# Three batches of a mixture of experts through sorted pairs instead of two

## The diff under test

`ROUTED` goes from 2 to 3. The sorted list has 1,536 rows, 19 tiles and 10 pairs; one dense batch with 8 units is left. Batch 2 gets its values, norm, gate and count in blocks 26 to 29 (values and norm were in 28 and 29, its gate behind block 31). The scatter of batch 0 moves ahead of the head expansion of batch 3, that of batch 1 behind the norm power of batch 2. GpSimd loads tiles 0 to 13, the SyncE queue tiles 14 to 18; the weights of all experts come before the tiles' weights in that queue, and neither waits for the scatters. The last norm's reciprocal root goes from a power on GpSimd to a first guess and four Newton steps on VectorE. The expert table of result rows and the gates move from the attention blocks into the tile stage. The bias of the routed batches moves from the tile stage into the dense units. The list is cleared in three transfers.

```diff
-ROUTED = 2
+ROUTED = 3
+CLEAR_PARTS = 3
+NEWTON = 4
+POOL_SLOTS = 14
+PICKS = ((0, B - 3), (B - 2, B - 2), (B - 1, B - 1))
...
+TILE_AT[BLOCKS - 1].append((B - 1, VALUES_T, TILES - 2))
 for _j in range(B - 1):
     TILE_AT[LAST_BLOCK[2 * _j] + 4 + LAG].append((_j, VALUES_T, 2 * _j))
-    for _i, _job_step in ((2, (_j, VALUES_T, 2 * _j + 1)), (3, (_j, LN2_T, None)), (4, (_j, GATE, None)),
-                          (5, (_j, COUNT, None))):
+    _hurry = (2, 2, 2, 2) if _j == B - 2 else (0, 0, 0, 0)
+    for _i, _job_step in ((2 - _hurry[0], (_j, VALUES_T, 2 * _j + 1)), (3 - _hurry[1], (_j, LN2_T, None)),
+                          (4 - _hurry[2], (_j, GATE, None)), (5 - _hurry[3], (_j, COUNT, None))):
...
 # SyncE's queue, behind the attention blocks
+            for e0 in range(0, E, E // PACKED_PARTS):
+                e1 = e0 + E // PACKED_PARTS
+                sp.dma_start(packed[:, e0:e1, :], t["packed"][e0:e1].rearrange("e p f -> p e f")
+                             ).then_inc(packed_loaded, 16)
...
-            sp.wait_ge(rows_scattered, 16 * 2 * TOP * ROUTED)
             for i in range(SLOT_TILES):
...
+            sp.wait_ge(row_ready, 1)
+            sp.wait_ge(rows_scattered, 16 * 2 * TOP * ROUTED)
+            sp.wait_ge(spread[PER_BATCH - 1], 32 * B)
+            for i in range(POOL_SLOTS, SLOT_TILES):
+                row = sp.value_load(start_at[0:1, i:i + 1], min_val=0, max_val=E * TOKENS - P)
+                sp.dma_start(slot_rows(i), t["xs"][bass.ds(row, P), :]).then_inc(slots_loaded[i // 2], 16)
...
 # GpSimd
             for b in range(1, B):
+                if b == B - 1:
+                    scatter(0)
                 expand(2 * b)
...
-            for j in range(ROUTED):
+            power(B - 2)
+            for j in range(1, ROUTED):
                 scatter(j)
-            power(B - 2)
             pool.wait_ge(row_ready, 1)
             pool.wait_ge(prep_done, done_count(B - 1, ROWS_3))
             pool.wait_ge(scores_done, (B - 1) * PER_BATCH)
-            for p in range(PAIRS):
+            for p in range((POOL_SLOTS + 1) // 2):
                 load_slots(p)
-            for p in range(PAIRS):
-                pool.wait_ge(slots_loaded[p], 16 * len(pair_tiles(p)))
-            power(B - 1)
...
 # TensorE, behind the attention blocks
             j = B - 1
+            turn(BLOCKS - 1)
+            values(TILES - 1)
             turn_slots(0)
             turn_slots(1)
             slot_hidden(0)
+            tile(j, VALUES_T, TILES - 1)
             slot_hidden(1)
-            turn(BLOCKS - 1)
-            tile(j - 1, GATE, None)
-            tile(j, VALUES_T, TILES - 2)
             turn_slots(2)
             turn_slots(3)
-            values(TILES - 1)
             slot_expert(0)
             for p in range(2, PAIRS):
                 slot_hidden(p)
                 if p + 2 < PAIRS:
                     turn_slots(p + 2)
                 slot_expert(p - 1)
-                (add_bias if p % 2 else turn_gates)((p - 2) // 2)
...
             hidden(0)
             slot_expert(PAIRS - 1)
+            turn_gates(0)
             hidden(1)
...
+            for i in range(E):
+                if i + 2 < E:
+                    hidden(i + 2)
+                if i < B:
+                    add_bias(i)
                 expert(i)
...
+                if i + 1 < B:
+                    turn_gates(i + 1)
...
 # VectorE
+            def rsqrt(w):
+                x, y, h, q = var_eps2[:, 0:w], guess[:, 0:w], halved[:, 0:w], square[:, 0:w]
+                dve.wait_ge(var2_ready, B)
+                link(dve.tensor_scalar(h, x.bitcast(I32), 1, None, ALU.arith_shift_right))
+                link(dve.tensor_scalar(y.bitcast(I32), h, -1.0, float(0x5f375a00), ALU.mult, ALU.add))
+                for i in range(NEWTON):
+                    link(dve.tensor_tensor(q, y, y, ALU.mult))
+                    link(dve.scalar_tensor_tensor(out=q, in0=q, scalar=-0.5, in1=x, op0=ALU.mult, op1=ALU.mult))
+                    link(dve.scalar_tensor_tensor(out=rstd2[:, 0:w] if i == NEWTON - 1 else y, in0=q, scalar=1.5,
+                                                  in1=y, op0=ALU.add, op1=ALU.mult))
...
             for p in range(2, PAIRS):
                 if p + 2 < PAIRS:
                     slots_out(p + 2)
                 slot_experts_out(p - 1)
-                (bias_out if p % 2 else gates_out)((p - 2) // 2)
                 if p == 2:
-                    tile_out(j, VALUES_T, TILES - 1)
-                    choose(B - 2)
+                    norm2(j)
                 if p == 3:
-                    pick(B - 2, B - 2)
+                    result_rows()
...
+                if p == 7:
+                    pick(*PICKS[0])
+                if p == 8:
+                    pick(*PICKS[1])
+                if p == 9:
+                    pick(*PICKS[2])
...
+            for e in range(E):
+                if e < B:
+                    bias_out(e)
+                add_expert(e)
+                if e + 1 < B:
+                    gates_out(e + 1)
+                if e >= E - 2:
+                    combine(e - E + 2)
+            for u in range(2, 2 * ROUTED):
+                combine(u)
```

More of the change, by code:

```diff
@@ L200 @@
 PREP_FIRST = {PER_BATCH * _b for _b in range(1, B - 1)}
-VALUES_AT = {LAST_BLOCK[_u] + 1 + LAG + _u % 2: _u for _u in range(TILES - 1)}
+VALUES_AT = {LAST_BLOCK[_u] + 1 + LAG + (_u % 2 if _u < TILES - 3 else 0): _u for _u in range(TILES - 1)}
 TILE_AT = [[] for n in range(BLOCKS)]
+TILE_AT[BLOCKS - 1].append((B - 1, VALUES_T, TILES - 2))
 for _j in range(B - 1):
     TILE_AT[LAST_BLOCK[2 * _j] + 4 + LAG].append((_j, VALUES_T, 2 * _j))
-    for _i, _job_step in ((2, (_j, VALUES_T, 2 * _j + 1)), (3, (_j, LN2_T, None)), (4, (_j, GATE, None)),
-                          (5, (_j, COUNT, None))):
+    _hurry = (2, 2, 2, 2) if _j == B - 2 else (0, 0, 0, 0)
+    for _i, _job_step in ((2 - _hurry[0], (_j, VALUES_T, 2 * _j + 1)), (3 - _hurry[1], (_j, LN2_T, None)),
+                          (4 - _hurry[2], (_j, GATE, None)), (5 - _hurry[3], (_j, COUNT, None))):
         if _job_step[1] < GATE or _j < ROUTED:
             TILE_AT[LAST_BLOCK[2 * _j + 1] + 2 + LAG + _i].append(_job_step)
+HURRIED = [(B - 2, GATE, None), (B - 2, COUNT, None)]
 NORM_AT = {n: j for n in range(BLOCKS) for j, step, u in TILE_AT[n] if step == LN2_T}
-COUNTED_AT = LAST_BLOCK[2 * ROUTED - 1] + 7 + LAG
+COUNTED_AT = [n for n in range(BLOCKS) if (ROUTED - 1, COUNT, None) in TILE_AT[n]][0]
 def done_count(b, step):
@@ L237, in gates_count @@
 def gates_count(j):
-    return 1 + max(0, j - ROUTED + 1)
+    return [i for i, (j0, j1) in enumerate(PICKS) if j0 <= j <= j1][0] + 1
 def build(nc, t):
@@ L306, in build @@
         var_eps2 = sb("var_eps2", [P, 2])
+        guess = sb("guess", [P, 2])
+        halved = sb("halved", [P, 2], I32)
+        square = sb("square", [P, 2])
         rstd2 = sb("rstd2", [P, 2])
@@ L365, in slot_x_ps, with tile_bank @@
             return sc[1][:, 0, :] if p % 2 and p > 1 else prep_ps[:, (p == 1) * 2 * P:(p == 1) * 2 * P + 2 * P]
-        def gate_bank(j):
-            return sc[1][:, 2:4, :] if j < ROUTED else prep_ps[:, :].rearrange("p (g n) -> p g n", g=2)
+        gates_ps = tile_ps[0:E, 0:2 * P]
+        bias_ps = prep_ps[:, 0:2 * D]
         mix_home = q_mix[:, 0].rearrange("p a s g h r -> p (a s g h r)")
         expand_home = q_expand[:, :].rearrange("p s h a c -> p (s h a c)")
-        key_home = kT[:, 0:B - 1, :].rearrange("p b n -> p (b n)")
-        IN_MIX, IN_EXPAND, PER_HALF = 7, 3, 3
+        key_home = kT[:, :, :].rearrange("p b n -> p (b n)")
+        IN_MIX, IN_EXPAND, EARLY = 7, 3, 6
+        def tile_bank(j, step):
+            return prep_ps if j == B - 2 and step != VALUES_T else tile_ps
         def weights(i):
@@ L625, in _ @@
                     sp.dma_start(b2_sb[:, :], t["b2"]).then_inc(b2_loaded, 16)
[L626 to L629, removed]
-            sp.wait_ge(lane_ready, 1)
-            sp.wait_ge(prep_done, done_count(B - 1, ROWS_3))
-            sp.wait_ge(scores_done, (B - 1) * PER_BATCH)
-            sp.wait_ge(rows_scattered, 16 * 2 * TOP * ROUTED)
[L635 to L640, removed]
+                if 8 <= n < 8 + CLEAR_PARTS:
+                    words = E * TOKENS * D // P // 256 // CLEAR_PARTS
+                    nothing = zeros[:, 0:512].bitcast(F32).unsqueeze(1).to_broadcast([P, words, 256])
+                    r0 = (n - 8) * words
+                    sp.dma_start(t["xs"].rearrange("(p r) d -> p (r d)", p=P).rearrange("p (r c) -> p r c", c=256)
+                                 [:, r0:r0 + words, :], nothing).then_inc(slots_cleared, 16)
             for e0 in range(0, E, E // PACKED_PARTS):
@@ L644, in _ @@
                              ).then_inc(packed_loaded, 16)
+            sp.wait_ge(lane_ready, 1)
+            sp.wait_ge(prep_done, done_count(B - 1, ROWS_3))
+            sp.wait_ge(scores_done, (B - 1) * PER_BATCH)
+            for i in range(SLOT_TILES):
```

(123 more changed lines are left out.)

68 lines of the change are left out of this document (34 added, 34 removed).

## The computation

```python
x = x + attention(layernorm(x), ctx)                      # 4 x 256 x 128, causal, 16 heads
y = layernorm(x)
raw = softmax(y @ gate)                                   # 8 experts
mask = one_hot(top_k(raw, 2)).sum(-2)
g = mask * raw / max((mask * raw).sum(-1), 1e-12)
h = relu(einsum('btd,edh->beth', y, W1) + b1)             # 128 -> 256, each expert
o = einsum('beth,ehd->betd', h, W2) + b2                  # 256 -> 128
out = x + einsum('bte,betd->btd', g, o)
```

## Baseline

| what | before |
|---|---|
| time, median of 3 runs | 173.14 us (172.59 to 174.33) |
| the profiled execution's own time | 173.77 us |
| its span | 171.6 us |
| TensorE matmul (PE) busy | 154.7 us, 90% of the span |
| VectorE (DVE) busy | 118.1 us, 69% |
| ScalarE (ACT) busy | 97.6 us, 57% |
| GpSimd (POOL) busy | 74.9 us, 44% |
| chain that ended last | PE 54%, DVE 21%, DMA 7%, POOL 7%, issue 6% |
| granted TensorE clock | 0.999 of full speed |

### Profiler output for the unedited kernel

The page is one execution under the profiler, slowest core; times in us unless marked ns, Lnnn a source line. Parts: engine busy times, 40 slices in busy tenths (PEclk is TensorE's granted clock), DMA queues, the critical chain, the costliest instruction groups (busy, mean ns, idle before and its releaser), DMA issues.

```text
span 171.6 us, 4790 instructions
## 1 busy us (share of the span) xinstructions
PE 154.7 (90%) x1754; PEld 129.0 (75%) x1755; DVE 118.1 (69%) x392; ACT 97.6 (57%) x266; POOL 74.9 (44%) x80
## 2 busy tenths in 40 slices
PE   6887797999999999998988797888899999999993
PEld 3456576778887788886877685577799999889992
DVE  2398974486978597977699888947289436635722
ACT  2384686894596793596783645474435435335350
POOL 8139599820355500547844406777510007720000
PEclk9999999999999999999999999999999999999999
DMA  5869999998893699412896158899932211211101
GB/s 147 251 149 245 219 191 225 190 237 186 256 306 34 50 240 201 89 12 17 145 246 164 46 141 240 276 303 277 373 104 61 61 52 31 61 31 34 51 12 31
DMA packets 34887, 25.68 MB, mean 150 GB/s; under 512 B 13648, under 2 KB 31040, under 8 KB 34736
## 3 DMA queue, kind: packets, MB, share of 16 engines
q1 hardware_dynamic: 32896, 22.49, 53.3%
q0 software_dynamic: 1376, 2.14, 6.1%
q10 hardware_dynamic: 592, 0.74, 1.3%
HBM read 11.59 MB, written 4.13 MB: 92 GB/s over the span
## 4 chain that ended last, share of the span: by engine, by line
PE 54%; DVE 21%; DMA 7%; POOL 7%; issue 6%; ACT 2%; SPq 0%; DVEq 0%; POOLq 0%
PE sc L855 11%; PE sc L1040 8%; PE sc L1025 8%; PE pt L885 7%; DVE probsT L1343 5%; POOL ctxT L726 4%; DMA kT<-slot_in,row_at 4%; PE pt L985 3%; PE prep_ps L817 3%; DMA wqkv<-in_wqkv 2%; PE sc L971 2%; DVE neg_max L1329 2%; PE tile_ps L905 2%; ACT probs L1166 1%; DVE q_sb L1295 1%
## 5 line engine op out<-in xcount | busy, mean ns | idle before, releaser
L1166 ACT ACTIVATE probs<-sc,neg_max 128x32 f32<-128x32 f32 (+7 forms) x128 | 39.4, 378 | 29.5 <-DVE neg_max L1329 15.9
L855 PE MATMUL sc<-windows,q_mix 128*64 128x128 f32 (+7 forms) x512 | 41.1, 299 | 1.9 <-issue 1.2
L855 PEld LDWEIGHTS sc<-windows,q_mix 128*64 128x64 f32 x512 | 26.6, 137 | 9.9 <-issue 5.2
L1343 DVE COPY probsT<-pt 128x512 f32<-128x512 f32 (+3 forms) x48 | 24.4, 508 | 8.0 <-PE pt L885 7.3
L885 PE MATMUL pt<-wide,probs 128*128 128x128 f32 (+3 forms) x172 | 25.7, 282 | 3.6 <-ACT probs L1166 3.6
L677 POOL TENSOR_TENSOR q_expand<-q_sb,wide 128x512 f32<-128x512 f32 x14 | 15.4, 1120 | 27.9 <-DVE v_one L1288 22.2
L885 PEld LDWEIGHTS pt<-wide,probs 128*128 128x128 f32 (+3 forms) x172 | 17.8, 131 | 9.2 <-ACT probs L1166 5.3
L1203 ACT ACTIVATE hT<-sc,packed 128x256 f32<-128x256 f32 x32 | 13.4, 470 | 16.8 <-PE sc L1025 16.8
L1542 DVE SCALAR_TENSOR_TENSOR x<-sc,gates,x 128x128 f32<-128x128 f32 x32 | 9.7, 346 | 14.1 <-PE sc L1040 14.1
L1040 PEld LDWEIGHTS sc<-packed,hT 128*128 128x128 f32 x128 | 16.7, 191 | 1.0 <-ACT hT L1203 0.2
L1329 DVE TENSOR_REDUCE neg_max<-sc 128x4 f32<-128x128 f32 (+7 forms) x32 | 16.1, 502 | 1.7 <-PE sc L864 1.3
(11 more groups left out here) (187 smaller groups left out, 262.1 us busy)
## 6 DMA issues: line engine op xcount, KB each, us to landing
packed<-in_packed SPq DMA_DIRECT2D x4, 514.0 KB
windows<-kT SPq DMA_DIRECT2D x8, 256.0 KB
slot_in<-zeros SPq DMA_DIRECT2D x1, 2048.0 KB, 9.5
q_mix<-in_packed SPq DMA_DIRECT2D x7, 257.0 KB, 3.3
windows<-kT SPq DMA_DIRECT2D x8, 224.0 KB, 4.6
windows<-kT SPq DMA_DIRECT2D x8, 192.0 KB
windows<-in_er SPq DMA_DIRECT2D x2, 672.0 KB, 9.4
windows<-in_packed SPq DMA_DIRECT2D x5, 257.0 KB, 3.3
```

The lines of the kernel that those rows point to most:

```text
L855: pe.matmul(sc[n % 2][HP * half:HP * (half + 1), g, 0:keys], q_mix[:, b % 2, half, s, group, :, :].rearrange("p h r -> p (h r)"), windows[ ...
L1166: last = act.activation(probs[:, n % 3, g * pitch(n):g * pitch(n) + keys], sc[n % 2][:, g, 0:keys], ACT.Exp, bias=neg_max[:, n % 4, g:g + 1])
L1343: last = dve.tensor_copy(out, src)
```

## Forecast, written ahead of the run

GpSimd was to set the end: last tile at 148 us, plus 2.6 to the gathers, 15.1 for them and 5 for landing, sum and store, about 170 against a span of 171.6. Predicted 171.3 us, range 166.5 to 176.5.

## Measured

The kernel now needs 4.4% more time.

The changed kernel takes 180.67 us (180.33 to 181.3, 4 runs) beside 172.87 us before: ratio 1.0442, 95% interval 1.0369 to 1.0515. It is slower by 7.8 us.

The account below looks back on a forecast made before the run.

Parts of the forecast that it names:

- the hurry: Inside attention: batch 2's steps come two blocks earlier, which with the tables gone from ahead puts its variance near 96 us.
- batch 2's variance: Inside attention: expected near 96 us, where the kernel before had it at 103.4 us.
- slots 9.7 us behind the variance: Between variance and scatter: batch 2's slots were expected near 105 us, its variance near 96.
- loads 8.4 behind the slots: Start of the tile stage: a scatter of four takes 8.8 us, so tile loads start near 114 us.
- the last GpSimd tile landed: Tile loads on GpSimd: pitch 1.26 us, tile 13 issues at about 130 us and lands near 134.
- The last tile: End of the tile stage: the last tile's output at about 148 us instead of 139.1.
- The tail: Behind the last tile: 2.6 us to the gathers, 15.1 for 12 gathers, some 5 for landing, sum and store.
- GpSimd's gathers were to set the end: End of the kernel: gathers and what follows end at about 170 us, dense work near 165.
- TensorE was to save 10 us: TensorE's work: eight dense units go, some 14 us, and two pairs of tiles come, about 4 us.
- The named danger: Strongest way to slower: batch 2's slots 4 us later, or TensorE's wait near 114 costs clock; about 176 us.
- The chance of 0.45 for faster: Whole kernel: faster by over 1% 0.45, within 1% 0.27, slower by over 1% 0.28.

## Afterwards

### Why the prediction was wrong

The forecast was 171.3 us, a little faster than before, and the kernel took 180.67. The main cause: with the third batch in the list, the tile stage and the last attention blocks hang on that batch's norm, gate, count and scatter, and this costs about 10 us, while the rest of the change returns only about 2. Two runs show it. With the list made from two batches (the early list) but all 19 tiles, 12 gathers and 8 dense units still run, the time fell from 1.0442 to 1.0170 of the kernel before. With the third batch's steps also put back two blocks inside attention (no hurry), it fell to 0.9877: 5.7 points in all, 9.7 us, about half from the later tile loads and half from the hurry inside attention. The converse points the same way: the kernel before with nothing but its tile loads held from 104.6 to 114.06 us took 185.37 us, 13.0 more, though there the wait held up the end of attention too.

Point by point:

- The forecast put batch 2's variance near 96 us because its steps move two blocks ahead and two tables leave the blocks. It came at 101.75. This is the step that failed, and most of the miss on the span follows from it. The scatter of batch 0, moved ahead of batch 3's query expansion on GpSimd, started that expansion at 73.64 us instead of 70.67, and the first block's maxima came at 93.1 instead of 91.0. The tables that left VectorE freed nothing, since TensorE then waited for the transfers of the expanded queries (landed at 92.03). And the blocks that took in the third batch's steps grew: from the maxima of block 24 to those of block 27, beside which the variance came, it took 8.7 us instead of 6.4. With that scatter alone put back, the variance came at 98.1 in one execution (101.34, less the 3.2 us by which it ran late from its start), so the scatter's place is more than half of the miss on the variance; yet that kernel took 181.03 us, as slow as the change, so it is not, by itself, the cause of the loss.
- The third batch's steps, moved two blocks ahead, were counted as free (the hurry). TensorE works in order, and stood 2.60 us for the norm between two blocks; block 31's maxima came 5.9 us later than before (116.7 against 110.8). With the early list they came at 117.1, and without the hurry on top of it at 112.2. From block 24 to block 31 that is 19.8 us without the hurry, as before, and 23.6 in the changed kernel.
- From there the sum was right in kind: slots 9.7 us behind the variance (9 forecast), loads 8.4 behind the slots (8.8), the last GpSimd tile landed 20.6 behind the first load (20), all shifted by about 6 us. The loads started at 119.9 against 114 forecast.
- The last tile was forecast at 148 and came at 155.4: 6.4 us from the late landing, and 1 us because the stage behind it took 14.9 us instead of 14. TensorE was done 12.4 us behind the landing; the last 2.5 are VectorE's, which worked out gates before it copied the output. With the table of result rows and the gates of the first three batches moved ahead of the tiles the kernel took 180.38 us, no change beyond the measurement.
- The tail was forecast at 22.7 us (2.6 + 15.1 + 5) and took 23.1, partly by luck. GpSimd's gathers were to set the end. In the chain that ended last stand the dense units, to 170.9 us, and then VectorE's sums of the gathered rows one behind the other, and no gather.
- The terms add up to 170.7, a span; the device time lay 2.2 us above the span before (173.77 against 171.6), so the sum stood for a time near 173 and not for the 171.3 stated.
- TensorE was to save 10 us: its busy time fell 6.8, part of it then at half clock; with the third batch neither in the list nor hurried it is 144.8, 9.9 less than before. That was right, and it did not matter, because the waiting was ahead of it.
- The named danger, slots 4 us later than thought or a slower clock, with 176 us, was the right one and too small: the slots came 6.4 us late. The chance of 0.45 for faster stood on a variance that no row showed.
- The clock was a small part of the changed kernel's own loss. It stood at 0.50 from 128 to 133 us behind TensorE's waits for the first two pairs of tiles (3.58 and 1.06 us), but TensorE caught up with the loads and waited again, 0.83 us, for the seventh pair at 140.4.

What stays open: how the loss splits between the two halves in the changed kernel itself, since with the early list alone the half clock behind the norm's wait was part of the hurry's price, and in the changed kernel's profiled execution it was not. The early list also brought the tiles' weights forward, from 114.8 to 95.7 us, and no run separates that.

### What to carry to other kernels

When a stage gets less work but a later input, compare what it waits for first and its length second: here 9.3 us gained behind the last tile met 16.2 lost ahead of it. Steps that are pulled forward between blocks of an in-order engine have a price there: ask what that engine will stand still for. And an estimate of when an input is ready needs a row for each engine that it passes; taking work off one engine moves nothing if the next wait ends later, as here the one for the query transfers.

### What the runs showed of the hardware

TensorE's granted clock fell to half after some short waits and not after others. In the run whose list was made from two batches, with the third still hurried, it stood 2.37 us for the third batch's norm, and then ran at 0.50 for over 6 us; the windows of that run (stretch; its length; busy us of PE, PEld, DVE, ACT, POOL; granted clock; DMA share; GB/s):

```profile
100.00:105.00 5.00, 2.63 (x28) 1.99 (x24) 3.42 (x12) 1.14 (x4) 2.77 (x3) 0.86 1.05 392
105.00:110.00 5.00, 5.00 (x34) 3.81 (x32) 3.62 (x17) 2.04 (x8) 3.79 (x4) 0.50 0.93 298
```

The same stretch of the changed kernel, with a wait of 2.60 us at the same place:

```profile
100.00:105.00 5.00, 2.31 (x31) 1.72 (x30) 3.90 (x14) 1.67 (x7) 2.49 (x3) 1.00 0.43 158
105.00:110.00 5.00, 4.37 (x72) 3.45 (x69) 4.24 (x18) 2.75 (x11) 2.25 (x3) 1.00 0.13 43
```

There it stayed at 1.00: eight score matmuls took 1.29 us behind the wait in one and 0.76 in the other. That this differs from one execution to the next, and not only between kernels, is shown by the run with the tables moved out from between the tiles, which has the same program as the changed kernel up to there. TensorE stood 2.60 us there too, and the same eight matmuls took 1.34 us:

```profile
102.95 1.34 PE L880 MATMUL sc<-windows,q_mix 128*64 128x160 f32 x8
```

Its granted clock was 0.50 from 103 to 105 us, and the slots came 11.1 us behind the variance instead of 9.7. These are the two levels, 1.2 and 2.4 GHz. The Trainium skill, in "TensorE: Matmul & The Clock Gate", section "HAM oscillation — how this bites in real kernels", says that waits for transfers between pieces of work send the clock down, so that the next piece starts cold. The kernel with held loads agrees: TensorE stood 9.65 us, to 121.5, the clock fell to 0.50 within that wait, and it was still 0.50 from 120 to 125 us, in the tiles' turns behind it.
